# Gate and up products in pairs of 16-bit floats instead of pairs of fp32r

**Profile.** The page is one execution under the profiler, slowest core; times in us unless marked ns, Lnnn a source line. Parts: engine busy times, 40 slices in busy tenths (PEclk is TensorE's granted clock), DMA queues, the critical chain, the costliest instruction groups (busy, mean ns, idle before and its releaser), DMA issues.

```text
span 1967.5 us, 26965 instructions
## 1 busy us (share of the span) xinstructions
PE 1891.0 (96%) x8320; PEld 1448.3 (74%) x8320; DVE 1237.6 (63%) x2503; ACT 783.4 (40%) x1499; POOL 323.8 (16%) x278
## 2 busy tenths in 40 slices
PE   5999989998999989789999999999999999999999
PEld 4677657665676656556888888888888888888887
DVE  5778877787778867686654455445544554455443
ACT  3777567764777466563211121112111211121111
POOL 3222212231222222211111011001100110011000
PEclk9999999999999999999999999999999999999999
DMA  7767467663766367872111111111111111111102
GB/s 177 165 137 149 79 129 147 141 128 75 151 144 137 75 143 143 134 124 57 59 36 49 49 60 37 48 49 58 39 49 48 56 40 48 48 56 40 48 19 86
DMA packets 436259, 170.06 MB, mean 86 GB/s; under 512 B 358121, under 2 KB 411113, under 8 KB 436201
## 3 DMA queue, kind: packets, MB, share of 16 engines
q1 hardware_dynamic: 436200, 169.42, 38.2%
HBM read 79.44 MB, written 4.98 MB: 43 GB/s over the span
## 4 chain that ended last, share of the span: by engine, by line
PE 53%; DVE 0%; issue 0%; ACT 0%
PE bank L184 18%; PE bank L186 18%; PE bank L185 18%; PE bank L378 0%; DVE x L1484 0%; DVE inter_lo L1477 0%; DVE act_buf L1470 0%; ACT inter_hi L1423 0%
## 5 line engine op out<-in xcount | busy, mean ns | idle before, releaser
L1115 DVE SCALAR_TENSOR_TENSOR prob<-prob,rinv 128x512 f16<-128x512 f32 x272 | 236.5, 870 | 71.5 <-ACT prob L949 70.4
L1413 ACT ACTIVATE act_buf<-bank 128x512 f32<-128x512 f32 x128 | 76.5, 598 | 497.5 <-PE bank L186 497.5
L949 ACT ACTIVATE prob<-prob,rinv 128x512 f16<-128x512 f32 x272 | 196.1, 721 | 135.7 <-DMA turned<-prob 72.1
L354 POOL TENSOR_TENSOR dq_w<-dq_turned,scale_cols 128x512 f32<-128x512 f16 x90 | 105.5, 1172 | 858.5 <-DMA dq_turned<-dq_codes 532.0
L1470 DVE TENSOR_TENSOR act_buf<-act_buf,bank 128x512 f32<-128x512 f32 x128 | 87.9, 687 | 216.9 <-PE bank L186 216.9
L939 ACT ACTIVATE prob<-bank,neg_max 128x512 f32<-128x512 f32 x272 | 185.8, 683 | 95.7 <-DVE neg_max L1121 89.9
L1423 ACT ACTIVATE inter_hi<-act_buf 128x512 fp32r<-128x512 f32 x128 | 80.9, 632 | 322.1 <-DVE act_buf L1470 322.1
L1121 DVE TENSOR_REDUCE neg_max<-bank 128x1 f32<-128x512 f32 x272 | 186.5, 686 | 22.4 <-PE bank L186 18.9
L184 PE MATMUL bank<-wd_hi,inter_hi 128*128 128x512 f32 x512 | 199.4, 390 | 0.7 <-DVE x L1484 0.7
L186 PE MATMUL bank<-wd_hi,inter_lo 128*128 128x512 f32 x512 | 199.2, 389 | 0.0
L185 PE MATMUL bank<-wd_lo,inter_hi 128*128 128x512 f32 x512 | 199.2, 389 | 0.0
(11 more groups left out here) (158 smaller groups left out, 3978.2 us busy)
## 6 DMA issues: line engine op xcount, KB each, us to landing
scale_cols<-scales_T SPq DMA_DIRECT2D x96, 256.0 KB
wq_st<-in_L_attn_Wq_dram SPq DMA_DIRECT2D x64, 256.0 KB, 3.2
wo_st<-in_L_attn_Wo_dram SPq DMA_DIRECT2D x64, 256.0 KB, 3.0
turned<-prob SPq DMA_TRANSPOSE x272, 3.1
x<-in_x_dram SPq DMA_DIRECT2D x4, 1024.0 KB, 9.8
packed<-L_ffn_gate_W_packed_dram SPq DMA_DIRECT2D x16, 256.0 KB, 2.9
packed<-n_L_ffn_up_W_packed_dram SPq DMA_DIRECT2D x16, 256.0 KB, 3.0
packed<-L_ffn_down_W_packed_dram SPq DMA_DIRECT2D x16, 256.0 KB, 4.0
```

Of the source, the lines that this page charges most:

```text
L354: pool.tensor_tensor(dq[2][n % 2], dq[1][n % 2], scale_cols[:, n % 3, :], ALU.mult).then_inc(dq_weight, 1)
L949: act.activation(prob16[:, j % 2, 0, :], prob[:, j % 2, :], ACT.Copy, scale=rinv14[:, p, j:j + 1]).then_inc(p_hi16_made, 1)
L1115: dve.scalar_tensor_tensor(out=prob16[:, j % 2, 1, :], in0=prob[:, j % 2, :], scalar=rinv14[:, p, j:j + 1], in1=prob16[:, j % 2, 0, :], op ...
```

**Timings so far.**

| what | value |
|---|---|
| time, median of 3 runs | 1970.72 us (1968.14 to 1970.81) |
| the profiled execution: its time, its span | 1969.29 us, 1967.5 us |
| TensorE matmul busy | 1891.0 us, 96% of the span |
| TensorE weight load busy (overlaps) | 1448.3 us, 74% |
| VectorE, ScalarE, GpSimd busy | 1237.6 us (63%), 783.4 us (40%), 323.8 us (16%) |
| mean granted TensorE clock | 0.994 |
| the chain that ended last, by engine | PE 53%, all others about 0% |

**Computes.**

```python
x = x + attn(layernorm(x), Wq, bq, Wk, bk, Wv, bv, Wo, bo)          # 16 heads of 128
x = x + xattn(layernorm(x), ctx, xWq, xbq, xWk, xbk)
x = x + ffn(layernorm(x), gate_W_packed, gate_scales, up_W_packed, up_scales, down_W_packed, down_scales)

def ffn(x, ...):                                  # tokens 4*512, hidden 512, MLP 4096
    Wg = dequant_nvfp4(gate_W_packed, gate_scales)          # [4096, 512]
    Wu = dequant_nvfp4(up_W_packed, up_scales)              # [4096, 512]
    Wd = dequant_nvfp4(down_W_packed, down_scales)          # [512, 4096]
    gate = jnp.einsum('th,nh->tn', xt, Wg)
    up = jnp.einsum('th,nh->tn', xt, Wu)
    gelu = jnp.tanh(0.7978845608028654 * (gate + 0.044715 * gate ** 3)) * gate * 0.5 + gate * 0.5
    return jnp.einsum('tn,hn->th', gelu * up, Wd)
```

**Change tried.** The normalised activations of the feed-forward part (`h3T`) and the gate and up weights (`wg`, `wu`) become pairs of fp16. Activations are multiplied by 2048 when they are split. Each weight row gets a power of two, from the largest absolute scale of the row: VectorE takes it from the scales once, after the first heads of the first batch, and GpSimd multiplies the scales by it in place of the fixed factor. For each gate or up unit GpSimd copies the factors that undo it (128x2), which gelu (on gate) and the product with up then apply. The matmul count is the same. Down keeps fp32r. Tiles that the attention shared with `hT`, `wg0` and `wu0` become tiles of their own.

```diff
--- before.py
+++ after.py
@@ -93,6 +93,11 @@
         hn = keep("hn", [P, NT, D])
         packed = keep("packed", [P, 3, 512], I32)
         scale_cols = keep("scale_cols", [P, 3, 512])
+        row_max = keep("row_max", [P, 2, F // P])
+        row_min = keep("row_min", [P, 2, F // P])
+        row_factor = keep("row_factor", [P, 2, F // P])
+        row_back = keep("row_back", [P, F // P, 2])
+        row_now = keep("row_now", [P, 2, NCH, 2])
         code_bits = keep("code_bits", [P, 2, 256], I32)
         scales_T = nc.dram_tensor("scales_T", (3, P * 512), F32, kind="Internal").ap()
 
@@ -160,6 +165,7 @@
         xm_mm = sem("xm_mm")
         xm_added = sem("xm_added")
 
+        rows_prepared = sem("rows_prepared")
         scales_scaled = sem("scales_scaled")
         scales_mm = sem("scales_mm")
         scales_out = sem("scales_out")
@@ -272,10 +278,10 @@
 
 
         hT = keep("hT_hi", [P, KC, S], F32R), keep("hT_lo", [P, KC, S], F32R)
-        h3T = [hT]
-
-        wg0 = keep("wg0_hi", [P, NCH, KC, P], F32R), keep("wg0_lo", [P, NCH, KC, P], F32R)
-        wu0 = keep("wu0_hi", [P, NCH, KC, P], F32R), keep("wu0_lo", [P, NCH, KC, P], F32R)
+        h3T = [(keep("h3T0_hi", [P, KC, S], F16), keep("h3T0_lo", [P, KC, S], F16))]
+
+        wg0 = keep("wg0_hi", [P, NCH, KC, P], F16), keep("wg0_lo", [P, NCH, KC, P], F16)
+        wu0 = keep("wu0_hi", [P, NCH, KC, P], F16), keep("wu0_lo", [P, NCH, KC, P], F16)
         wd0 = keep("wd0_hi", [P, NCH, D], F32R), keep("wd0_lo", [P, NCH, D], F32R)
 
         def load_codes(sp, g):
@@ -291,6 +297,8 @@
         CODE_BITS = 0x0E000E00
         SIGN_BITS = np.int32(np.uint32(0x80008000).view(np.int32)).item()
         CODE_SCALE = 16384.0
+        H_SCALE, W_EXPONENT = 2048.0, 11
+        EXPONENT, ONE, SMALLEST = 0x7F800000, 1 << 23, 2.0 ** -90
 
         def unit_index(g, n):
 
@@ -344,14 +352,17 @@
             sp.dma_start_transpose(dq[1][n % 2].rearrange("p (c n) -> p c n", c=KC), dq[0][n % 2].bitcast(F16))\
               .then_inc(codes_turned[n % 2], 16)
 
-        def unit_weight(pool, dq, g, n):
+        def unit_weight(pool, dq, g, gp, n, k):
 
             u = unit_index(g, n)
             pool.wait_ge(cols_loaded[n % 3], slot_uses(g, n, 3) * 16 + 16)
             pool.wait_ge(codes_turned[n % 2], slot_uses(g, n, 2) * 16 + 16)
             if not (isinstance(g, int) and g == 0 and n < 2):
                 pool.wait_ge(w_lo_made, START + u - 1)
-            pool.tensor_tensor(dq[2][n % 2], dq[1][n % 2], scale_cols[:, n % 3, :], ALU.mult).then_inc(dq_weight, 1)
+            ins = pool.tensor_tensor(dq[2][n % 2], dq[1][n % 2], scale_cols[:, n % 3, :], ALU.mult)
+            if k < NCH:
+                ins = pool.tensor_copy(row_now[:, gp, k, :], row_back[:, bass.ds(g * NCH + k, 1), :].squeeze(1))
+            ins.then_inc(dq_weight, 1)
 
         def weight_place(sets, k):
 
@@ -369,7 +380,8 @@
         def unit_lo(dve, dq, sets, g, n, k):
             dve.wait_ge(w_hi_made, unit_index(g, n) + 1)
             hi, lo = weight_place(sets, k)
-            dve.tensor_tensor(lo, dq[2][n % 2], f32(hi), ALU.subtract).then_inc(w_lo_made, 1)
+            hi = hi if k < 2 * NCH else f32(hi)
+            dve.tensor_tensor(lo, dq[2][n % 2], hi, ALU.subtract).then_inc(w_lo_made, 1)
 
 
         def l3_transpose(pe, b, t, bank):
@@ -381,13 +393,14 @@
         def l3_hi_tile(act, b, t, bank):
             act.wait_ge(l3_mm, START + b * NT + t + 1)
             act.activation(h3T[b][0][:, :, t * P:(t + 1) * P], bank[:].rearrange("p (c n) -> p c n", c=KC),
-                           ACT.Copy).then_inc(l3_hi, 1)
+                           ACT.Copy, scale=H_SCALE).then_inc(l3_hi, 1)
 
         def l3_lo_tile(dve, b, t, bank):
             dve.wait_ge(l3_hi, START + b * NT + t + 1)
             cols = slice(t * P, (t + 1) * P)
-            dve.tensor_tensor(h3T[b][1][:, :, cols], bank[:].rearrange("p (c n) -> p c n", c=KC),
-                              f32(h3T[b][0][:, :, cols]), ALU.subtract).then_inc(l3_lo, 1)
+            dve.scalar_tensor_tensor(out=h3T[b][1][:, :, cols], in0=bank[:].rearrange("p (c n) -> p c n", c=KC),
+                                     scalar=H_SCALE, in1=h3T[b][0][:, :, cols], op0=ALU.mult,
+                                     op1=ALU.subtract).then_inc(l3_lo, 1)
 
         def gate_up_products(pe, sets, banks, b, n):
 
@@ -415,14 +428,14 @@
             v_min = sb("v_min", [P, 1])
             v_factor = sb("v_factor", [P, 1])
             v_back = sb("v_back", [P, 1])
-            wkv_p = wg0
+            wkv_p = pair("wkv", [P, 2, KC, HD])
             bq = sb("bq", [P, H])
             bk = sb("bk", [P, 1])
             bv = sb("bv", [P, 1])
             bo = sb("bo", [P, D])
             xbq = sb("xbq", [P, 1])
             xbk = sb("xbk", [P, 1])
-            xwT = [wu0[0][:, n].rearrange("p (a c) d -> p a c d", a=2) for n in range(2)]
+            xwT = [w[:].rearrange("p (a c) d -> p a c d", a=2) for w in pair("xwT", [P, 2 * CC, HD])]
             ctx_sb = sb("ctx_sb", [P, NT, C])
             ctxT = wd0
 
@@ -474,10 +487,7 @@
                        (H + 2, 2): KEY}
             ITEMS_AFTER = (VALT, XQ, XK)
             ITEM_BANK = [ps_q] * 4 + [ps_s[0], ps_s[1], ps_q, ps_q, ps_s[0], ps_s[1]]
-            P_SCALE, H_SCALE = 16384.0, 2048.0
-
-            EXPONENT, ONE = 0x7F800000, 1 << 23
-            SMALLEST = 2.0 ** -90
+            P_SCALE = 16384.0
             HALVES = (0, 1), (2, 3)
 
             UNIT0 = H - UNITS - 2
@@ -666,7 +676,7 @@
                             pool.tensor_tensor(wq[p][1][:], wq_st[:, p], f32(wq[p][0][:]), ALU.subtract)\
                                 .then_inc(wq_lo_made, 1)
                         if j == 1 and unit is not None:
-                            unit_weight(pool, hn_dq, 0, unit)
+                            unit_weight(pool, hn_dq, 0, 0, unit, ORDER[unit])
                         if j == 2 and at_work(i, 3, H):
 
                             pool.wait_ge(wo_hi_made, START + b * H + i - 2)
@@ -685,12 +695,14 @@
                 for i in (0, 1):
                     iteration(0, i, i % 2, True)
                 pool.wait_ge(scales_loaded, 48)
-                for n in range(3):
-                    raw, cols = scales_raw[n], scale_cols[:, n, :]
-                    if n < 2:
-                        raw = raw.rearrange("p (n k) -> p k n", k=D // BLK)
-                        cols = cols.rearrange("p (k n) -> p k n", k=D // BLK)
-                    pool.tensor_scalar(cols, raw, CODE_SCALE, None, ALU.mult).then_inc(scales_scaled, 1)
+                pool.wait_ge(rows_prepared, 4)
+                for n in range(2):
+                    raw = scales_raw[n].rearrange("p (n k) -> p k n", k=D // BLK)
+                    cols = scale_cols[:, n, :].rearrange("p (k n) -> p k n", k=D // BLK)
+                    factor = row_factor[:, n, :].unsqueeze(1).to_broadcast((P, D // BLK, F // P))
+                    pool.tensor_tensor(cols, raw, factor, ALU.mult).then_inc(scales_scaled, 1)
+                pool.tensor_scalar(scale_cols[:, 2, :], scales_raw[2], CODE_SCALE, None, ALU.mult)\
+                    .then_inc(scales_scaled, 1)
 
                 def batch(b, more):
                     pipeline(pool, b, iteration, more)
@@ -1230,6 +1242,23 @@
                     item_lo_part(0, n, acc[n] if n < CTX else ITEM_BANK[n])
                 dve.wait_ge(x_loaded[1], 16 * (B - 1))
                 first_heads(0, False)
+                dve.wait_ge(scales_loaded, 48)
+                for n in range(2):
+                    raw = scales_raw[n].rearrange("p (n k) -> p n k", k=D // BLK)
+                    dve.tensor_reduce(row_max[:, n, :], raw, AX.X, ALU.max)
+                    ins = dve.tensor_reduce(row_min[:, n, :], raw, AX.X, ALU.min, negate=True)
+                ins.then_inc(rows_prepared, 1)
+                rows = [row_max[:], row_factor[:], row_back[:].rearrange("p n m -> p m n")]
+                dve.wait_ge(rows_prepared, 1)
+                dve.scalar_tensor_tensor(out=rows[0], in0=rows[0], scalar=SMALLEST, in1=row_min[:], op0=ALU.max,
+                                         op1=ALU.max).then_inc(rows_prepared, 1)
+                rows = [a.bitcast(I32) for a in rows]
+                dve.wait_ge(rows_prepared, 2)
+                dve.tensor_scalar(rows[0], rows[0], EXPONENT, None, ALU.bitwise_and).then_inc(rows_prepared, 1)
+                dve.wait_ge(rows_prepared, 3)
+                dve.tensor_scalar(rows[1], rows[0], -1.0, (2.0 * 127 + 14 + W_EXPONENT) * ONE, ALU.mult, ALU.add)
+                dve.tensor_scalar(rows[2], rows[0], -(11.0 + W_EXPONENT) * ONE, None, ALU.add)\
+                   .then_inc(rows_prepared, 1)
 
                 def batch(b, more):
                     pipeline(dve, b, iteration, more)
@@ -1270,9 +1299,12 @@
             def pair(name, shape):
                 return sb(name + "_hi", shape, F32R), sb(name + "_lo", shape, F32R)
 
```

(34 more changed lines are left out.)

**Estimate beforehand.** TensorE's rate of issue was taken to bound the feed-forward part; 33.5 - 2.5 - 4 = 27 us saved, from 1970.7 to about 1943.5 us, range 1936 to 1954 us.

**Outcome.** Faster: a run takes 1.4% less time than it did.

The changed kernel takes 1940.03 us (median of 4 runs, 1939.4 to 1943.7) against 1970.76 us for the kernel before in the same comparison (median of 4, 1968.14 to 1972.38). The ratio is 0.9856, 95% interval 0.9842 to 0.987: faster by 1.4%.

The account below looks back on a forecast made before the run.

Parts of the forecast that it names:

- pace of issue: Feed-forward gate and up: 16-bit matmuls start every 0.2158 us instead of 0.2267 us, so 3072 matmuls save 33.5 us.
- Changes of format: Feed-forward, between 16-bit gate/up and fp32r down: 128 round trips at 10 to 40 ns, 2.5 us in the sum.
- Row preparation: Once at the start: VectorE's reductions and GpSimd's later scales cost 2 to 7 us on the path, 4 summed.
- The rival, a longer chain through gelu that stops TensorE: Feed-forward: TensorE waits at each of 64 steps, say 0.8 us against 0.52 saved; near 1988 us; chance of slower 0.04.

**Why the prediction held, and which of its terms did not.**

The prediction was 1943.5 us, between 1936 and 1954 us, and 1940.03 us was measured.

**The main cause: pace of issue.** The prediction said that the feed-forward part runs at TensorE's rate of issue, and that a 128x128 by 512 matmul starts every 0.2158 us with fp16 operands and every 0.2267 us with fp32r, so that 3072 matmuls bring 33.5 us. This is what the runs show as the cause of the measured gain: inside the new 16-bit stretches the starts lie 0.216 us apart, and with fp32r put back for gate and up, while the row factors, the scaling and the added operations stayed, the kernel took 1966.99 us, 0.9998 of the kernel before (0.9989 to 1.0008). With down in fp16 as well, it took 1917.13 us beside 1966.87 us for the kernel before; the feed-forward part was 49.7 us shorter, where 10.9 ns for each of 4608 matmuls make 50.2 us. The 0.2158 us is also what the Trainium skill, page "TensorE: Matmul & The Clock Gate", section "Back-to-back issue gap", gives for 512 columns at 2.4 GHz as the gap of an isolated matmul (N / 2.4 + 2.5 ns); the trace agrees for 16-bit operands, and for fp32r it shows 0.2267 us. For a stream of weight loads and matmuls the same section of the Trainium skill states about 131 ns at 512 columns; the streams of this case take 215.8 and 226.7 ns, and the measurement decides.

**Changes of format: right in kind, under-sized.** The prediction allowed 10 to 40 ns for each of 128 round trips between 16-bit gate and up and fp32r down, and put 2.5 us into its sum, less than the 3.2 us in the middle of that range. The feed-forward part became 28.1 us shorter instead of 33.5 us; the missing 5.4 us are 42 ns for each round trip. With down in fp16 too, so that no change is left, 4.9 us came back beyond the pace of down itself. The cost isn't in the step into down but in the slower steps behind either change.

**Row preparation: the step that failed.** The prediction put 2 to 7 us on the path, 4 us in the sum, for four reductions and some small operations on VectorE and for GpSimd's later start on the scales, since TensorE already waited 4.33 us for VectorE in that stretch. The operations took 3.3 us (44.40 to 47.7 us), close to the 3.5 us estimated, but on the path they cost about 1 us: from the scores ahead of them to the first products of the probabilities with the values it was 9.8 and 10.3 us in two profiles without them and 10.8 to 11.5 us in four with them. Those products wait for the DMA transpose of the first head's fourth tile of probabilities, which was issued 1.75 us later and landed 3.5 us after its issue instead of 5.0 us. The wait of 4.33 us ended before the preparation began; the wait right behind it is the one that had to be looked at. With GpSimd's later start 0.92 us came back, so that nothing is left of the cost: three of VectorE's operations, which had run beside the work on the scales, became shorter by that. GpSimd's next query weights, begun at 53.20 instead of 45.35 us, are not what TensorE is seen to wait for in that stretch. With fp32r put back and the preparation kept, the kernel took 1966.99 us beside 1966.87 us; the interval, from 2.2 us less to 1.6 us more, has no room for 2 us.

**The rest.** That the middle lies so close is luck: changes of format under-sized by about 3 us and a preparation over-sized by about 4 us nearly cancelled. Of the 30.7 us between the medians the feed-forward part explains 28.1 us. The attention ended 1.8 us earlier in the changed kernel's profile, but that is no effect of the change that can be shown: two profiles with the same attention code, the kernel before and the one of it that loads half the weight columns in gate and up, reach the same point at 917.22 and 912.45 us. The rival, a longer chain through gelu that stops TensorE, didn't occur: gelu grew from 598 to 687 ns and the product with up from 687 to 750 ns, in idle time, and TensorE was busy for all 200 us of the window looked at.

**What stays open** is what inside an fp32r matmul takes the 10.9 ns. A shorter weight load alone doesn't bring them back: with 64 instead of 128 weight columns the load fell from 188 to 134 ns and the matmuls still started 0.230 us apart. Whether the 10.9 ns go with the matmul or with its 512 columns wasn't measured. Why VectorE is slower beside GpSimd's work on the scales is open, too; shown is only that the two fall together.

**What to carry to other kernels.**

Where TensorE issues without a gap, read the pace from the starts of matmuls of the same shape in another stage of the same trace, not from their recorded lengths or the weight load's busy share: the load's share of the span fell from 74% to 60%, the time by 1.4%. Count the changes of format that a partial conversion makes; here each round trip cost about 40 ns, nearly a fifth of a matmul, and converting the last fp32r operand gave its own gain and theirs. For added work early in a pipeline, look at the idle time behind the place where it is put, not only at the wait ahead of it, and at what the engines beside it do at that time.

**What the runs showed of the hardware.**

Halving the weight columns makes no half load: 128 to 64 columns went from 188 to 134 ns in fp32r, and in fp16 from 98 up to 110 ns. The Trainium skill, "TensorE: Matmul & The Clock Gate", section "Weight-path perf modes — Fast Weight Load (FWL) and DoubleRow", says that the fast load needs a full 128-column weight that is not FP32; the 110 ns for 64 columns beside 98 ns for 128 agree with it.

With 64-column fp16 matmuls next to 128-column fp32r ones a round trip of formats cost 0.31 us more than with full fp16 weights, and the kernel lost 37.6 us in the feed-forward part while the 16-bit stretch kept its pace of 0.216 us; the same 64-column edit with fp32r on both sides showed no such gap, only 0.230 us instead of 0.2267 us in the narrower matmuls. A factor for each partition in place of none made ScalarE's gelu of 128x512 from PSUM 89 ns longer (598 to 687 ns; 690 ns with fp32r put back).

VectorE's split of 128x512 probabilities to fp16 took 1.24 us while GpSimd multiplied the scales, in both profiled kernels that do it then, and 0.75 us at the same place in the four that do it later.
